# First layer of a graph network: block sums kept in PSUM banks that registers address

**Trace summary.** One profiled execution on the slowest core, in us unless ns is written; L12 is line 12 of the kernel. 1 busy time (PEld: TensorE's weight loads), 2 busy tenths in 40 slices (PEclk: granted clock), 3 DMA queues, 4 the chain that ended last, 5 costly groups with the idle time before them and its releaser, 6 DMA issues. The chain is left out here.

```text
span 3883.3 us, 74650 instructions
## 1 busy us (share of the span) xinstructions
PE 2879.7 (74%) x10652; PEld 1423.2 (37%) x10653; DVE 2744.2 (71%) x5100; ACT 1850.9 (48%) x7083; POOL 2303.2 (59%) x2824
## 2 busy tenths in 40 slices
PE   6847767777777777777888888888888888888660
PEld 4633434444444444443333333333333333333220
DVE  6554444444444444445889988889888988989889
ACT  2501111111111111114888888888888888888330
POOL 0145555555555555554777777777777777777525
PEclk9957777777777777778999999999999999999985
DMA  4413333333333333335888888888888888888628
GB/s 124 113 49 88 90 87 89 89 88 93 94 84 95 86 92 90 89 87 193 275 268 274 271 271 271 270 271 271 271 272 270 271 269 267 278 270 272 203 83 215
DMA packets 268498, 699.56 MB, mean 180 GB/s; under 512 B 41072, under 2 KB 89532, under 8 KB 267920
## 3 DMA queue, kind: packets, MB, share of 16 engines
q0 software_dynamic: 161792, 544.33, 44.3%
q1 hardware_dynamic: 106128, 150.31, 12.9%
HBM read 614.24 MB, written 80.24 MB: 179 GB/s over the span
## 5 line engine op out<-in xcount | busy, mean ns | idle before, releaser
L736 POOL DMA_INDIRECT arena<-xg_rows,gather_rows x880 | 836.8, 951 | 893.9 <-PE bank L1402 435.6
L903 ACT ACTIVATE arena<-arena 128x64 f32<-128x64 f32 x5104 | 1269.0, 334 | 15.1
L748 POOL DMA_INDIRECT arena<-kv_rows,gather_rows x928 | 900.7, 971 | 515.8 <-issue 454.4
L1436 PE MATMUL bank<-arena 128*128 x1856 | 931.3, 625 | 324.4 <-DVE arena L1224 221.3
L1176 DVE SCALAR_TENSOR_TENSOR arena<-arena,att,bank 128x128 f32<-128x128 f32 x880 | 304.5, 346 | 705.2 <-PE bank L1402 490.7
L1402 PE MATMUL bank<-arena 128*128 128x128 f32 x1760 | 439.1, 399 | 409.4 <-DVE arena L1176 361.1
L1224 DVE TENSOR_TENSOR arena<-arena,bank 128x1024 f32<-128x1024 f32 x464 | 564.8, 1217 | 201.0 <-DMA arena<-kv_rows,gather_rows 120.0
L1436 PEld LDWEIGHTS bank<-arena 128*128 128x128 f32 x1856 | 317.5, 191 | 759.5 <-issue 759.5
L1390 PE MATMUL bank<-arena 128*128 128x512 f32 x1176 | 558.7, 634 | 8.0 <-issue 7.2
L1230 DVE TENSOR_REDUCE arena<-arena 128x16 f32<-128x1024 f32 x464 | 561.3, 1210 | 0.1
L1402 PEld LDWEIGHTS bank<-arena 128*128 128x128 f32 x1760 | 344.6, 275 | 522.8 <-DVE arena L1176 450.0
(11 more groups left out here) (149 smaller groups left out, 1965.2 us busy)
## 6 DMA issues: line engine op xcount, KB each, us to landing
kv_rows<-arena SPq DMA_DIRECT2D x49, 512.0 KB, 2.9
arena<-in_x_dram SPq DMA_DIRECT2D x96, 256.0 KB, 2.7
arena<-kv_rows,gather_rows POOLq DMA_INDIRECT x928
arena<-xg_rows,gather_rows POOLq DMA_INDIRECT x880
x_rows<-arena SPq DMA_DIRECT2D x98, 128.0 KB
h_rows<-arena SPq DMA_DIRECT2D x98, 128.0 KB
q_rows<-arena SPq DMA_DIRECT2D x49, 256.0 KB, 3.4
arena<-q_rows SPq DMA_DIRECT2D x98, 128.0 KB
```

The source lines that it names most:

```text
L736: pool.indirect_dma_start(out=xg_in[:, 2 * it.r + t, :], out_offset=None, in_=xg_dram, in_offset=bass.IndirectOffsetOnAxis(ap=gather_rows[ ...
L748: pool.indirect_dma_start(out=kv_in[:, it.r % RING, t, :], out_offset=None, in_=kv_dram, in_offset=bass.IndirectOffsetOnAxis(ap=gather_row ...
L903: last = nc.scalar.activation(message[:, it.r % RING, t, h, 0:DH], kv_in[:, it.r % RING, t, D + h * DH:D + (h + 1) * DH], ACT.Copy, scale= ...
L1436: last = nc.tensor.matmul(bank[:, 2 * (it.r % 2) + t, :], onehotT[:, it.r % 2, t, :], q_ring[:, bass.ds(windows[t] % QR * D, D)], start=Tr ...
```

**Old kernel.**

| | before |
|---|---|
| time, median of 3 | 3882.43 us (3880.85 to 3885.43) |
| profiled execution: time, span | 3884.96 us, 3883.3 us |
| TensorE products busy | 2879.7 us (74%) |
| VectorE busy | 2744.2 us (71%) |
| ScalarE busy | 1850.9 us (48%) |
| GpSimd busy | 2303.2 us (59%) |
| first gather of the first layer | at 224.91 us |

**Reference program.**

```python
h = jnp.maximum(_layernorm(x, axis=-1), 0.0)
# first layer
xg = h @ W_gcn                                   # 6250 x 128
msg = xg[src] * edge_attr[:, None]               # one row per edge
s = jax.ops.segment_sum(msg, dst, num_segments=6250) + b_gcn
x = x + s @ W_fc.T + b_fc
h = jnp.maximum(_layernorm(x, axis=-1), 0.0)
# second layer: attention along the same edges, from q, k, v = h @ Wq, h @ Wk, h @ Wv
...
```

**Change tried.** The products of a block's slots are summed in PSUM: block b has bank b modulo 4, whose address comes from a register that TensorE loads for every slot from a table of block numbers. A bank is opened by a product of zeros with `start=True`, and closed by one with `stop=True`; the slots' products have neither. VectorE's additions and the sums in SBUF are gone, and ScalarE takes a finished sum from the bank. The 512-wide product with `W_fc` and the transposes share bank 4, so the product waits for ScalarE's copy of the transposes, which ScalarE now makes ahead of the evacuations of k and q; q moves to bank 7. TensorE looks for ended blocks right after the pair, and no more one pair later. ScalarE finds ended blocks by the table that TensorE and VectorE use.

```diff
-        finished = c.take(NS, dt=i32)
+        block_of = c.take(NS, dt=i32)
...
+        def slot_block(engine, it, t):
+
+            at = it.n * 2 + t
+            at = block_of[0:1, at:at + 1] if it.fixed else block_of[0:1, bass.ds(at, 1)]
+            return engine.value_load(at, min_val=0, max_val=NB - 1)
+
+        def sum_bank(blocks):
+
+            return (blocks + (GROUP - 1)) % GROUP * 512
...
                 # ScalarE
-                def block_end(blocks, i):
-                    it.wait(act, added, per=2)
-                    nc.scalar.activation(hidden, block_sum[:, i, :], ACT.Identity, bias=b_gcn_col[:, :]).then_inc(hidden_ready, 1)
+                def block_end(blocks):
+                    act.wait_ge(closed, blocks)
+                    nc.scalar.activation(hidden, wide[:, bass.ds(sum_bank(blocks), P)], ACT.Identity,
+                                         bias=b_gcn_col[:, :]).then_inc(hidden_ready, 1)
+                    with act.If(blocks > 1):
+                        turned_rows(before_last(blocks))
                     with act.If(blocks > 2):
                         attention_rows(before_last(blocks, 2))
-                    with act.If(blocks > 1):
-                        turned_rows(before_last(blocks))
...
                 # VectorE
-                it = Item(turn, place, -1, FP, LP)
-                if it.exists:
-                    it.wait(dve, summed)
-                    for t in range(2):
-                        at = (2 * it.r + t) % GROUP
-                        wait_tile(dve, added, it, (t + 1) % 2, back=1 - t)
-                        nc.vector.scalar_tensor_tensor(block_sum[:, at, :], block_sum[:, (at - 1) % GROUP, :],
-                                                       pair_scalar(same_block, it, t),
-                                                       bank[:, it.r % 2, t * P:(t + 1) * P], ALU.mult,
-                                                       ALU.add).then_inc(added, 1)
...
                 # TensorE
-                    it.wait(pe, added, back=2, per=2)
                     for t in range(2):
-                        last = nc.tensor.matmul(bank[:, it.r % 2, t * P:(t + 1) * P], xg_in[:, 2 * it.r + t, :],
-                                                onehot_w[:, 2 * it.r + t, :], start=True, stop=True)
+                        block = slot_block(pe, it, t)
+                        last = nc.tensor.matmul(wide[:, bass.ds(block % GROUP * 512, P)], xg_in[:, 2 * it.r + t, :],
+                                                onehot_w[:, 2 * it.r + t, :], start=False, stop=False)
                     last.then_inc(summed, 1)
+
                 def block_end(blocks):
+                    nc.tensor.matmul(wide[:, bass.ds(sum_bank(blocks), P)], zeros[0:1, :], zeros[0:1, :], start=False,
+                                     stop=True).then_inc(closed, 1)
                     with pe.If(blocks > 1):
                         turn_h1(before_last(blocks))
                     pe.wait_ge(hidden_ready, blocks)
-                    nc.tensor.matmul(bank[:, 2, :], hidden, w_fcT, start=True, stop=True).then_inc(fc_done, 1)
+                    pe.sem_inc(pe_go, 1)
+                    nc.tensor.matmul(wide[:, bass.ds(sum_bank(blocks), P)], zeros[0:1, :], zeros[0:1, :], start=True,
+                                     stop=False)
+                    with pe.If(blocks > 1):
+                        pe.wait_ge(h1T_ready, before_last(blocks))
+                        pe.sem_inc(pe_go, 1)
+                    nc.tensor.matmul(bank[:, 4, :], hidden, w_fcT, start=True, stop=True).then_inc(fc_done, 1)
                     with pe.If(blocks > 1):
                         with pe.If(blocks > 2):
                             banks_free(before_last(blocks, 2))
                         project(before_last(blocks))
 
-                each_counted(pe, Item(turn, place, -1, FP, LP), block_end)
+                each_counted(pe, it, block_end)
```

More of the change, by code:

```diff
@@ L181, in build_program @@
         ARENA = RING * 2 * 2 * D + TURN * 2 * WINDOW + 2 * 2 * P + RING * 2 * AW + 2 * 2 * D + 2 * 2 * HEADS + QR * D
-        ARENA = max(ARENA, KT * 3 * D + 9 * D + (2 * LONG + GROUP + 1) * P)
+        ARENA = max(ARENA, KT * 3 * D + 9 * D + (2 * LONG + 2) * P)
         arena = sb("arena", [P, ARENA])
@@ L216, in build_program @@
         onehot_w = c.take(LONG, P)
-        block_sum = c.take(GROUP, P)
+        zeros = c.take(P)
         hidden = c.take(P)
@@ L389, in build_program @@
         summed = sem("summed")
-        added = sem("added")
+        zeros_ready = sem("zeros_ready")
+        closed = sem("closed")
         index2_ready = sem("index2_ready")
@@ L837, in attention_rows @@
                 act.sem_inc(act_go, 1)
-                nc.scalar.activation(q_out, bank[:, 4, :], ACT.Copy).then_inc(q_evacuated, 1)
+                nc.scalar.activation(q_out, bank[:, 7, :], ACT.Copy).then_inc(q_evacuated, 1)
             def turned_rows(count):
                 act.wait_ge(turned, count)
-                nc.scalar.activation(h1T, bank[:, 3, :], ACT.Copy).then_inc(h1T_ready, 1)
+                nc.scalar.activation(h1T, bank[:, 4, :], ACT.Copy).then_inc(h1T_ready, 1)
             def edges0(turn, place):
@@ L863, in block_end @@
                     nc.scalar.activation(h1, x1, ACT.Relu, bias=shift[:, 0:1], scale=scale[:, 0:1]).then_inc(h1_ready, 1)
-                each_finished(act, it, block_end)
+                each_counted(act, it, block_end)
             run_steps(act, FP, LP, 1, edges0, LP, peeled=1)
@@ L1059, in _ @@
             link(nc.vector.tensor_tensor(group_ends[0:1, :], total_row, any_row, ALU.mult))
[L1060 to L1066, removed]
+            link(nc.vector.tensor_copy(block_of[0:1, :], block_row))
             dve.wait_ge(tables_in_psum, 1)
@@ L1133, in _ @@
                 dve.wait_ge(n0.stored[r], 16 * len(range(r, NB, RING)))
-            link(nc.vector.memset(block_sum.rearrange("p g n -> p (g n)"), 0.0))
+            nc.vector.memset(zeros, 0.0).then_inc(zeros_ready, 1)
             dve.wait_ge(weights_in, 64)
@@ L1147, in first_residual @@
                 dve.wait_ge(fc_done, blocks)
-                nc.vector.tensor_tensor(x1, x_in, bank[:, 2, :], ALU.add).then_inc(x1_ready, 1)
+                nc.vector.tensor_tensor(x1, x_in, bank[:, 4, :], ALU.add).then_inc(x1_ready, 1)
                 dve.wait_ge(x1_ready, blocks)
@@ L1381, in turn_h1 @@
                 for k in range(KT):
-                    last = nc.tensor.transpose(bank[:, 3, k * P:(k + 1) * P], h1[:, k * P:(k + 1) * P], ident[:, :])
+                    last = nc.tensor.transpose(bank[:, 4, k * P:(k + 1) * P], h1[:, k * P:(k + 1) * P], ident[:, :])
                 last.then_inc(turned, 1)
@@ L1389, in project @@
                     for k in range(KT):
-                        last = nc.tensor.matmul(bank[:, 4 + i, :], h1T[:, k * P:(k + 1) * P],
+                        last = nc.tensor.matmul(bank[:, 4 + i if i else 7, :], h1T[:, k * P:(k + 1) * P],
                                                 w_qkv[:, k, i * D:(i + 1) * D], start=(k == 0), stop=(k == KT - 1))
@@ L1413, in block_end @@
                         project(before_last(blocks))
-                each_counted(pe, Item(turn, place, -1, FP, LP), block_end)
-            run_steps(pe, FP, 0, 1, edges0, LP, peeled=1)
+                each_counted(pe, it, block_end)
+            pe.wait_ge(zeros_ready, 1)
+            for place in range(GROUP):
+                nc.tensor.matmul(bank[:, place, 0:P], zeros[0:1, :], zeros[0:1, :], start=True, stop=False)
+            run_steps(pe, FP, 0, 0, edges0, LP, peeled=1)
+            for place in range(GROUP):
+                nc.tensor.matmul(bank[:, place, 0:P], zeros[0:1, :], zeros[0:1, :], start=False, stop=True)
             turn_h1(NB)
```

**Outcome.** Run time went up by 1.5%.

The changed kernel takes 3941.8 us (median of 4 runs, 3933.68 to 3944.47) against 3883.93 us of the kernel before beside it (median of 4): ratio 1.0146, 95% interval 1.0128 to 1.0163. It is slower by 58 us. The profiled execution has a span of 3942.7 us, 59.4 us more than before.

The account below looks back on a forecast made before the run. Bounds per block: GpSimd 23.1 us, TensorE 20 to 28.5 us (block end plus nine pairs at 5 to 13 us). Expected 27.5 instead of 31.9 us: 49 x 4.4 is 215 us less, 3665 us, range 3500 to 3820.

Parts of the forecast that it names:

- the strongest way to slower: First layer's edge loop: loads and branches fully exposed, TensorE at low clock, 35 us per block, about 4030 us; slower 0.12.
- taking away the additions frees much: First layer's edge loop: removing VectorE's additions removes TensorE's wait for VectorE, 284.2 us of the profiled stretch.
- GpSimd's own pace: GpSimd's gathers in the first layer, alone: 1.285 us each, 23.1 us per block; about 3450 us with everything hidden.
- branches and loads could take the gain back: TensorE in the first layer's loop: exposed loads, branches and low clock make 18 us for nine pairs, plus 2 us loop stalls.
- the loads' term: TensorE's block-number loads per pair: second layer's issue gaps, 0.96 us; with products, 0.5 to 1.5 us per pair.
- the block end: TensorE's work closing each block: 14.2 us, plus about 1 us for two zero products and the wait for ScalarE's copy.
- the wait that the forecast counted: Block end: the 512-wide product, sharing one bank, waits for ScalarE's copy of the transposes; part of about 1 us added.

**Why the prediction was wrong.**

The forecast was 3665 us, by a block period of 27.5 us instead of 31.9; measured were 3941.8 us, with a block period of 32.4 us where the kernel before had 31.7. The path named as the strongest way to slower (register loads exposed in full, the clock low between them, 35 us per block) is the one that came about in part: some loads stayed hidden.

The main cause is what TensorE's sequencer, the part that reads the engine's instruction stream, does ahead of each product: it loads the slot's block number and turns it into an address, 0.93 us from a pair's first slot to its second, 818 us over 880 slots. At 577 of the 880 slots the product's weight load starts within 0.1 us of the end of its address. With loads and addresses left out (all sums in one bank at a fixed address) the same kernel took 3514.2 us, 428 us less; with one load per pair for both slots, 3565.8 us; with the loads kept and fixed addresses, 3780.6 us.

Right were these steps:

- That taking away the additions frees much. Without loads, dropping them and their waits brought the kernel from 3884 to 3514 us, about 370 us. With the numbers loaded on both sides and used on neither it brought 210 us: the kernel before with the loads added took 3990.9 us, the changed one with fixed addresses 3780.6. The changed kernel as it is, with register addresses as well, took 3941.8.
- That GpSimd's own pace, 23.1 us per block, is the next limit. The kernel without loads ran at 23.9 us per block; from 400 to 1400 us its TensorE waited 65.4 us for gathers, while GpSimd still waited 91.1 us for TensorE.
- That branches and loads could take the gain back, and that the clock would then stay at its low level part of the time: the granted clock was 0.70 to 0.72 as before, an average over times at 2.4 GHz (1.00 from 1010 to 1016 us, behind the projections) and at 1.2 GHz (0.50 from 1019 to 1031 us, after idle gaps of 0.44 and 1.62 us between slots).

The step that failed is the size of the loads' term. It was read as 0.96 us per pair at most exposed, from TensorE's issue gaps in the second layer, where a pair loads two numbers as well; with the products, 0.5 to 1.5 us per pair, 5 to 13 us per block. But those gaps were 24 over 600 us in which some 150 pairs went through, and most of TensorE's waits there were put down to VectorE: they show what loads leave over where an engine waits for others anyway, not what they take. The wait for VectorE, and the loads' own record in the same trace of the kernel before:

```profile
PE bank L1436 <- DVE arena L1224: 69.7, 86, 1.5
L544 PEldq TENSOR_LOAD <-window_of x928: 294/301/352, 1788.2 to 3627.8; - x186
```

In the first layer a pair costs 2 x 0.93 us in loads and addresses, and every second pair about 1 us for the look for ended blocks. For 18 slots that is about 16.7 + 4.6 = 21 us of the sequencer's time per block. What runs ahead behind the projections hides some 6 us, and 16.1 us were measured outside the block end, where the forecast had about 12. Had the load's records in the second layer been read, 0.30 us each, together with the steps about them, they would have given the price.

The Trainium skill, page "Perfetto Trace Analysis", section "Sequencer Loop", says that a sequencer puts engine instructions into a queue and executes control instructions itself. The trace agrees: seven slots' products ran together in 1.84 us behind 12 us of projections, five of their addresses ready before those ended, and once they were used up the slots of a pair came at the sequencer's 0.92 to 0.97 us.

Smaller misses: the block end was put at 15.2 us, with 1 us for the zero products and the wait for ScalarE's copy of the transposes, and took 16.3. The closing product takes 0.72 us ahead of the transposes, and from the transposes to the 512-wide product 1.89 us pass where 0.90 did. In these 1.89 us lie the opening product and the copy: no idle time stands before the 512-wide product, but at every block it starts 0.14 us after the copy's end, so the wait that the forecast counted is there, beneath the opening product. Both zero products made twice cost 31 us more. The start of the loop was 17 us longer, which was not forecast; with the loads and addresses left out it was 9 us shorter than before, so most of the longer start is theirs as well.

**What to carry to other kernels.**

In this kernel a register address is paid in the engine's instruction stream, ahead of the product and in order; where a product takes 0.26 us (seven in 1.84 us) to 0.79 us and its address 0.93 us, the address sets the pace. Price a load by the records of its own steps, times the number of loads between two points at which the queue runs empty, and not by the idle time seen in a stage where the engine waits for others. If a register must be loaded, load once for several products: here, halving the loads and addresses was worth 376 us of 428.

**What the runs showed of the hardware.**

- A number loaded from SBUF into a register of TensorE took 0.30 us (median of 880), with the steps before and behind it 0.74 us up to the ready address.
- Loads kept without use of the value cost 266 us of 428, so that the address costs too, 161 us, 0.18 us per slot, although its own step is recorded at 0.09 us; from load to load a pair took 0.78 us without the address and 0.93 us with it.
- At 577 of 880 slots TensorE's weight load for the product started within 0.1 us of the end of its address, mostly at 0.05 us.
- A zero product over a single row is recorded as long as a slot's product over 128 rows: 0.79 us for its two passes at the low clock, where a lone slot's also took 0.79 us. A second one behind the first put off what followed by 0.42 us (the transposes) and 0.30 us (the 512-wide product).
